# Start addresses of the on-chip buffers: from multiples of 32 bytes to multiples of 64

## The chip, the cores and the metric

The kernel runs on one core of a Trainium2 chip. A core has five engines that work side by side: TensorE (PE in the profile, with its weight loads apart as PEld), VectorE (DVE), ScalarE (ACT), GpSimd (POOL) and SyncE (SP), which here only issues transfers. The engines read and write SBUF, a memory of 128 partitions in which a tensor takes the same byte range of every partition; TensorE writes its products to PSUM. An "address" below is the byte offset in a partition at which a tensor begins.

The metric is the device time of one execution in microseconds (us), as the median of several runs. Lower is better.

## The reference, cut to what matters

Sixteen batches of 512 tokens, 512 wide, go through two layers, each around a residual. All is float32.

```
x = x + xattn(ctx, layernorm(x))
  xattn: z = layernorm(ctx @ W_in + b_in)                      # 77 rows a batch
         h = (silu(pe @ Wp1 + bp1) @ Wp2 + bp2) * window       # a filter of 1024 rows
         c = convolution of h with z along the sequence, 512 outputs of 1024
         xr = ffn(x, W1a 512x1024, W1b 1024x512, silu)
         y  = ffn(xr * c, W2a 512x1024, W2b 1024x512, silu)
x = x + ffn2(layernorm(x))
  ffn2:  scores = rows @ w_router; the best 256 of each batch's 512 rows
         h = gelu(rows @ W1 512x2048 + b1); update = sigmoid(score) * (h @ W2 2048x512 + b2)
         the updates are added to their rows
```

## The kernel before, in words

The program is written out engine by engine; order and waits on semaphores are fixed in the code. There is no scheduler. It has a setup (filter, context rows, spectra) and three stages, which the tensors' prefixes name:

- **A** (`af_`, `a_`): for each of 16 batches the first feed-forward network and the convolution, the latter as products of spectra on VectorE and an inverse transform on TensorE.
- **B** (`bf_`, `b_`): for each of 16 batches the second feed-forward network, then scores and ranks of the rows.
- **C** (`cf_`, `c_`): for each of 8 pairs of batches the third network, on the 2 x 256 chosen rows.

All three networks are one class, `Ffn`. Each float32 operand is held as a pair of halves, high and low (`h` and `l` in the names), whose sum is the number, and a product is three passes: high x high, low x high, high x low (`passes`). A step *f* handles 128 hidden columns for 512 rows. It is 12 matmuls of the **up product** (`up_product`, through `product` at L217: 4 chunks of the inner dimension x 3 passes, from `xT` and the first weights into `up`) and 12 of the **down product** (`down_product`, L729: 4 tiles of rows x 3 passes, from `hid` and the second weights into `acc`). Each of these 24 matmuls is 128x128 by 128x512, and each loads its own stationary operand first. In the up product the stationary operand is a slice of the weights and the moving one, 512 columns wide, is `xT`. In the down product the stationary operand is a slice of `hid` and the moving one is a row block of the second weights. Stages A and B have 16 x 8 steps each, C has 8 x 16: 128 steps and 3072 such matmuls a stage. `down_product` of step f-2 follows `up_product` of step f, so that ScalarE (L743, L747) and VectorE (L758) have more than a step's time to make `hid`.

Between batches TensorE transposes the next input (L737, operands `a_hat`, `b_hat`, `tokens`). In A it also makes the spectrum of the context rows (L1095, `a_zn` and `dft_z`) and the inverse transform (L217, `a_prh`, `a_prl` and `tables`; 24 matmuls a batch, of which `tables` is the stationary operand).

Tensors are put one behind the other. The allocator begins each at the next multiple of 32 bytes. `Place` holds a float32 and a split view of the same bytes, so it works out the address itself with the same rounding.

The addresses that result, for what TensorE reads (remainders of the address by 64 and by 128; "after" is the changed program, built):

| tensor | read as | before: by 64, by 128 | after: by 64, by 128 |
|---|---|---|---|
| `weights`, `spectra` (all weights but one) | both | 0, 64 | 0, 64 |
| `af_xT`, `af_hid`, `a_hat`, `a_zn`, `a_pr` | both | 0 (`af_xT` 0, `af_hid` 0 by 128) | 0 (`af_xT` 64, `af_hid` 64) |
| `tables`, `dft_z` | stationary | 32, 96 | 0, 0 |
| `set_hidden` (halves of the filter's hidden layer) | both | 32, 96 | 0, 0 |
| `bf_xT`, `bf_hid` | moving, stationary | 32, 32 | 0, 64 |
| `b_hat` | transposed | 32, 32 | 0, 64 |
| `c_w2h` (high half of C's second weights) | moving | 32, 32 | 0, 64 |
| `cf_xT`, `cf_hid` | moving, stationary | 32, 96 | 0, 0 |
| `tokens0` (C's input, transposed) | transposed | 32, 96 | 32, 96 |

Within a tensor every slice that a matmul reads begins a multiple of 512 bytes further on, apart from the context rows of the setup.

Of the kernel before, what the change touches and what calls it, by code (L numbers as in the profile page):

```python
# [26 lines left out]
F32 = mybir.dt.float32  # L27
F32R = mybir.dt.float32r
# [3 lines left out]
P = 128  # L32
# [30 lines left out]
class LayerNorm:  # L63
# [3 lines left out]
    def __init__(self, nc, sb, sem, name, const):  # L67
        self.nc, self.const = nc, const
        self.stats = sb(name + "_stats", [P, NT, 6])
        self.mv = sb(name + "_mv", [P, NT, 2])  # L70
        self.veps = sb(name + "_veps", [P, NT])
        self.rstd = sb(name + "_rstd", [P, NT])
        self.s_stats = sem(name + "_stats_done")
        self.s_seen = sem(name + "_stats_seen")
        self.s_mv = sem(name + "_mean_var_done")
        self.s_veps = sem(name + "_veps_done")
        self.s_rstd = sem(name + "_rstd_done")
        self.prod = sb(name + "_prod", [P, NT])
        self.shift = sb(name + "_shift", [P, NT])
        self.s_prod = sem(name + "_mean_times_rstd")  # L80
        self.s_shift = sem(name + "_shift_done")
# [141 lines left out]
    return flat[:, at:at + k * n].rearrange("p (k n) -> p k n", k=k)  # L223


class Place:


    def __init__(self, nc, ctx, name, n, at=None):
        if at is None:  # L230
            at = -(-nc.sbuf_base // 32) * 32
            self.split = ctx.enter_context(nc.sbuf_tensor(name, [P, n], F32R))
        else:
            self.split = nc.alloc_sbuf_tensor_at(name, [P, n], F32R, offset=at)
        self.raw = nc.alloc_sbuf_tensor_at(f"{name}_raw", [P, n], F32, offset=at)
        self.at = at
# [7 lines left out]
def setup(nc, T, weights, spectra, tables, fz, s_fz, b1, zhi, zlo, gpad, const, s_g2, X0, s_x0,  # L244
# [4 lines left out]
    with ExitStack() as ctx:  # L249
        ctx.enter_context(nc.cleanup_on_exit())  # L250
        def sb(n, shape, dt=F32):
            return ctx.enter_context(nc.sbuf_tensor(f"set_{n}", shape, dt))

        def sem(n):
            return nc.alloc_semaphore(name=f"set_{n}")
# [11 lines left out]
        w1, w2 = ffn_weights(weights)  # L267
        G1, G2 = (spectra.raw[:, n * 2 * NP * D:(n + 1) * 2 * NP * D] for n in range(2))
        g1c, be1c, b1c = (sb(n, [P, KC if n != "b1c" else NF]) for n in ("g1c", "be1c", "b1c"))
        m_wp1 = Halves(nc, sem, "wp1", T["Wp1"], *wp1)  # L270
        m_pet = Halves(nc, sem, "positions", T["peT"], *pet)
        m_wp2 = Halves(nc, sem, "wp2", T["Wp2"], *wp2)
        m_win = Halves(nc, sem, "w_in", T["W_in"], *win)
        m_ct = Halves(nc, sem, "context", T["ctxT"], *ct, parts=KC)
        m_dft = Halves(nc, sem, "dft_g", T["dft_g"], *dft)
        fz_lo = sb("dft_z_lo", [ZPH[0], 2, 2 * P])
        s_fraw, s_fhi, s_flo = sem("dft_z_loaded"), sem("dft_z_hi_done"), sem("dft_z_lo_done")
        m_inv = Halves(nc, sem, "dft_inv", T["dft_inv"], *inv)
# [5 lines left out]
        w2a = [place.raw[:, c * L:c * L + F] for c in (3, 4, KH + 3, KH + 4)]  # L284
        s_w2a = [sem(f"w2a_loaded{k}") for k in range(KC)]
        bp1 = sb("bp1", [P, KH])
        bp2 = sb("bp2", [P, D])
        negl = sb("negl", [P, L // P])
# [387 lines left out]
class Ffn:  # L676
# [3 lines left out]

    def __init__(self, nc, ctx, name, nf, func, w1, w2, b1):
        def sb(n, shape, dt=F32):
            return ctx.enter_context(nc.sbuf_tensor(f"{name}_{n}", shape, dt))

        def sem(n):
            return nc.alloc_semaphore(name=f"{name}_{n}")

        self.nc, self.nf, self.func, self.w1, self.w2, self.b1 = nc, nf, func, w1, w2, b1
        self.xT = [sb(f"xT{h}", [P, KC, 512], F32R) for h in "hl"]
        self.hid = [sb(f"hid{h}", [P, 2, 512], F32R) for h in "hl"]  # L690
        self.acc = [ctx.enter_context(nc.psum_tensor(f"{name}_acc{t}", [P, D], F32)) for t in range(NT)]
        self.up = [ctx.enter_context(nc.psum_tensor(f"{name}_up{t}", [P, 512], F32)) for t in range(2)]
        self.side = [ctx.enter_context(nc.psum_tensor(f"{name}_side{t}", [P, 512], F32)) for t in range(2)]
        self.s_up = sem("hidden_product_done")
        self.s_act = sem("hidden_act_done")
        self.s_hi = sem("hidden_hi_done")
        self.s_hid = sem("hidden_split_primed")
        self.s_down = sem("hidden_used_primed")
        self.s_acc = sem("outputs_free_primed")
        self.s_sum = sem("output_tile_summed")  # L700
        self.s_t = sem("transposed")
        self.s_thi = sem("transposed_hi_done")
        self.s_xT = sem("input_ready")
# [92 lines left out]
def stage_a(nc, T, weights, spectra, tables, fz, s_fz, b1, s_g2, X0, s_x0, X1, s_ys, zhi, zlo, y_dram, ident, const,  # L796
            next_w1, s_y0, ln0, bias_dram, s_bst, b_bias, s_bias_b):
    with ExitStack() as ctx:
        ctx.enter_context(nc.cleanup_on_exit())
        def sb(n, shape, dt=F32):  # L800
            return ctx.enter_context(nc.sbuf_tensor(f"a_{n}", shape, dt))

        def sem(n):
            return nc.alloc_semaphore(name=f"a_{n}")
# [6 lines left out]
        ffn = Ffn(nc, ctx, "af", NF, ACT.Silu, w1, w2, b1)  # L811
        X = [X0, X1]
        hat = sb("hat", [P, 2, D])
        b2 = sb("b2", [P, D])
        zn = sb("zn", [P, 2, D], F32R)
        zs = sb("zs", [P, 4, D])
        SLOTS = 4
# [454 lines left out]
def stage_b(nc, T, weights, m_w1, b1, cols, s_cols, bias, s_bias, next_w1, Y, s_ys, s_y0, s_sel, y_dram, out, xs_dram, ident, const, rk):  # L1272
    with ExitStack() as ctx:
        ctx.enter_context(nc.cleanup_on_exit())
        def sb(n, shape, dt=F32):
            return ctx.enter_context(nc.sbuf_tensor(f"b_{n}", shape, dt))

        def sem(n):
            return nc.alloc_semaphore(name=f"b_{n}")
# [1 line left out]
        m_w2 = Halves(nc, sem, "w2b", T["W2b"], *weights.halves(0, NF, D), parts=4)  # L1281
        ffn = Ffn(nc, ctx, "bf", NF, ACT.Silu, (m_w1.hi, m_w1.lo), (m_w2.hi, m_w2.lo), b1)
        X = sb("x", [P, NT, D])
        hat = sb("hat", [P, 2, D])
        b2 = sb("b2", [P, D])
        ln0 = LayerNorm(nc, sb, sem, "bln0", const)
        s_vec = sem("vectors_loaded")
# [220 lines left out]
def stage_c(nc, T, weights, spectra, m_w1, sel, s_sel, xs_dram, out, ident, rk):  # L1508
    with ExitStack() as ctx:  # L1509
        ctx.enter_context(nc.cleanup_on_exit())  # L1510
        def sb(n, shape, dt=F32):
            return ctx.enter_context(nc.sbuf_tensor(f"c_{n}", shape, dt))

        def sem(n):
            return nc.alloc_semaphore(name=f"c_{n}")

        w1 = [cut3(spectra.split, 0, KC, FM), cut3(weights.split, KC * FM, KC, FM)]
        w2 = [sb("w2h", [P, NFM, D], F32R), cut3(weights.split, 0, NFM, D)]
        m_w2 = Halves(nc, sem, "w2", T["W2"], *w2, cut3(weights.raw, 0, NFM, D), parts=8)
        b1 = sb("b1", [P, NFM])  # L1520
        ffn = Ffn(nc, ctx, "cf", NFM, ACT.Gelu_apprx_tanh, w1, w2, b1)
        upd = rk.x1
        b2 = sb("b2", [P, D])
        NR = NB * TOP // P
        meta = sb("meta", [P, NB, 2, 2])
# [336 lines left out]
```

How the kernel before makes its waits and increments, by code:

```python
    def dve(self, dve, x, n):  # L83
        for t in range(NT):
            self.nc.vector.bn_stats(self.stats[:, t, :], x[:, t, :]).then_inc(self.s_stats, 1)
        dve.wait_ge(self.s_stats, NT * n + NT)
        dve.sem_inc(self.s_seen, 1)
        for t in range(NT):
            self.nc.vector.bn_aggr(self.mv[:, t, :], self.stats[:, t, :]).then_inc(self.s_mv, 1)
# [1 line left out]
    def pool(self, pool, n, shift=False):  # L92
        pool.wait_ge(self.s_mv, NT * n + NT)
        self.nc.gpsimd.tensor_tensor(self.veps[:, :], self.mv[:, :, 1], self.const[:, 1, :],
                                     ALU.add).then_inc(self.s_veps, 1)
        pool.wait_ge(self.s_veps, n + 1)
        self.nc.gpsimd.tensor_tensor(self.rstd[:, :], self.veps[:, :], self.const[:, 0, :],
                                     ALU.pow).then_inc(self.s_rstd, 1)
        if shift:
            pool.wait_ge(self.s_rstd, n + 1)
            self.nc.gpsimd.tensor_tensor(self.prod[:, :], self.mv[:, :, 0], self.rstd[:, :], ALU.mult)\
                .then_inc(self.s_prod, 1)
            pool.wait_ge(self.s_prod, n + 1)
            self.nc.gpsimd.tensor_tensor(self.shift[:, :], self.const[:, 2, :], self.prod[:, :],
                                         ALU.subtract).then_inc(self.s_shift, 1)
# [22 lines left out]
    def dve(self, dve, x, n, tiles):  # L129
        for t in tiles:
            self.nc.vector.bn_stats(self.stats[:, t, :], x[:, t, :]).then_inc(self.s_stats, 1)
        dve.wait_ge(self.s_stats, NT * n + tiles[-1] + 1)
        dve.sem_inc(self.s_seen, 1)
```

## Time and profile before

| | |
|---|---|
| three timed runs | 2584.87, 2586.45, 2586.42 us; median 2586.42 |
| the profiled execution, its own time | 2586.97 us |
| its span, first to last instruction | 2585.2 us |
| what lies around the span | 1.8 us |
| mean granted TensorE clock | 0.984 of full speed |
| instructions | 30818, of them 10706 matmuls with 10706 weight loads |
| TensorE (PE) busy | 2452.8 us, 95% |
| VectorE busy | 1485.1 us, 57% |
| ScalarE busy | 951.1 us, 37% |
| GpSimd busy | 542.0 us, 21% |

How to read it: the span is one execution. "Busy" is the union of an engine's instructions. Matmuls overlap, and their ends are modelled. So the duration of one, near 395 ns for 128x512, is not its share of the time; the distance from one start to the next is, near 232 ns. The timeline gives starts to 0.01 us, and so a step's length, from the first matmul of an up product to the first of the next, can be read from two rows.

### The profile page before, as it was taken

To read this page: it belongs to the slowest core of one execution; us is meant where nothing else is said; L and a number is where in the kernel's file an instruction comes from. 1 tells how busy PE (TensorE), PEld (TensorE's weight loads), DVE (VectorE), ACT (ScalarE), POOL (GpSimd) and SP (SyncE) were. 2 spreads that over 40 slices of the span, in tenths; PEclk is the share of its full clock that TensorE was granted. 3 is DMA by queue.
4 is the path that set the end of the run, shared out by engine and by line. 5 is a ranking of instruction groups with operands and counts; after the bars stand their busy time and mean duration, and the time that the engine had idled before them with its cause. 6 is when DMAs were issued, how large, how long until landed. Compare 5 with 4: busy or idle time off the path is not lost. (4 is left out here: it accounts for less than half of the span.)

```text
span 2585.2 us, 30818 instructions
## 1 busy us (share of the span) xinstructions
PE 2452.8 (95%) x10706; PEld 1957.4 (76%) x10706; DVE 1485.1 (57%) x2671; ACT 951.1 (37%) x1540; POOL 542.0 (21%) x588
## 2 busy tenths in 40 slices
PE   6889999999999999799999999999899999999997
PEld 4467777777777777677787787877678888888886
DVE  7568888888888888366666666665541211211111
ACT  4444444444444443333333333333342222222222
POOL 3211211221211220233344344333010000000000
PEclk9989999999999999899999999999899999999999
DMA  4721111111111111512222222222211110110111
GB/s 175 239 65 41 51 62 48 40 40 40 49 62 48 40 40 39 188 66 98 82 85 94 85 94 84 87 101 87 102 50 17 32 33 0 32 32 4 29 17 17
DMA packets 87745, 167.55 MB, mean 65 GB/s; under 512 B 13796, under 2 KB 14284, under 8 KB 87302
## 3 DMA queue, kind: packets, MB, share of 16 engines
q1 hardware_dynamic: 77958, 141.55, 16.0%
q0 software_dynamic: 9728, 25.24, 4.3%
q8 instruction: 34, 0.56, 0.1%
q14 instruction: 25, 0.20, 0.0%
HBM read 97.18 MB, written 66.28 MB: 63 GB/s over the span
## 5 line engine op out<-in xcount | busy, mean ns | idle before, releaser
L758 DVE TENSOR_TENSOR cf_hidl<-cf_up,cf_hidh 128x512 fp32r<-128x512 f32 x128 | 88.5, 692 | 553.4 <-ACT cf_hidh L747 553.4
L729 PE MATMUL bf_acc<-weights,bf_hidh 128*128 128x512 f32 x1024 | 346.6, 400 | 1.2 <-DVE weights L194 1.2
L729 PE MATMUL af_acc<-weights,af_hidh 128*128 128x512 f32 x1024 | 343.3, 397 | 0.0
L217 PE MATMUL bf_up<-bf_xTh,spectra 128*128 128x512 f32 x1024 | 323.8, 397 | 1.5 <-issue 1.5
L217 PE MATMUL af_up<-af_xTh,weights 128*128 128x512 f32 x1024 | 322.5, 396 | 0.0
L217 PEld LDWEIGHTS bf_up<-bf_xTh,spectra 128*128 128x128 f32 x1024 | 193.5, 189 | 49.4 <-issue 1.8
L1012 DVE TENSOR_TENSOR a_ta<-a_ta,a_tb 128x512 f32<-128x512 f32 x288 | 229.0, 795 | 2.2
L217 PEld LDWEIGHTS af_up<-af_xTh,weights 128*128 128x128 f32 x1024 | 193.0, 188 | 46.6
L729 PEld LDWEIGHTS bf_acc<-weights,bf_hidh 128*128 128x128 f32 x1024 | 192.7, 188 | 45.8 <-DVE weights L194 1.4
L729 PEld LDWEIGHTS af_acc<-weights,af_hidh 128*128 128x128 f32 x1024 | 192.7, 188 | 43.9
L758 DVE TENSOR_TENSOR bf_hidl<-bf_up,bf_hidh 128x512 fp32r<-128x512 f32 x128 | 88.0, 688 | 214.7 <-ACT bf_hidh L747 214.7
L217 PE MATMUL cf_up<-cf_xTh,spectra 128*128 128x512 f32 x512 | 202.9, 396 | 1.5 <-issue 1.5
L217 PE MATMUL bf_up<-bf_xTl,spectra 128*128 128x512 f32 x512 | 203.9, 398 | 0.0
L729 PE MATMUL cf_acc<-c_w2h,cf_hidh 128*128 128x512 f32 x512 | 202.7, 396 | 1.2 <-DVE weights L194 1.2
L217 PE MATMUL cf_up<-cf_xTh,weights 128*128 128x512 f32 x512 | 203.6, 398 | 0.0
L217 PE MATMUL cf_up<-cf_xTl,spectra 128*128 128x512 f32 x512 | 203.2, 397 | 0.0
L217 PE MATMUL af_up<-af_xTl,weights 128*128 128x512 f32 x512 | 202.7, 396 | 0.0
L729 PE MATMUL bf_acc<-weights,bf_hidl 128*128 128x512 f32 x512 | 202.3, 395 | 0.0
L729 PE MATMUL af_acc<-weights,af_hidl 128*128 128x512 f32 x512 | 201.9, 394 | 0.0
L729 PE MATMUL cf_acc<-weights,cf_hidh 128*128 128x512 f32 x512 | 201.8, 394 | 0.0
L729 PE MATMUL cf_acc<-c_w2h,cf_hidl 128*128 128x512 f32 x512 | 201.2, 393 | 0.0
L1008 DVE TENSOR_TENSOR a_tb<-spectra_raw,a_zs 128x512 f32<-128x512 f32 x288 | 191.9, 685 | 1.1
(166 smaller groups left out, 4084.1 us busy)
## 6 DMA issues: line engine op xcount, KB each, us to landing
y_mid<-tokens SPq DMA_DIRECT2D x32, 512.0 KB, 4.0
tokens<-y_mid SPq DMA_DIRECT2D x16, 1024.0 KB, 7.8
b_x<-in_x SPq DMA_DIRECT2D x16, 1024.0 KB, 5.6
out<-rk_u SPq DMA_DIRECT2D x16, 1024.0 KB, 4.3
tokens<-in_x SPq DMA_DIRECT2D x30, 512.0 KB, 7.1
tokens<-rows_by_rank SPq DMA_DIRECT2D x16, 512.0 KB, 4.3
weights_raw<-in_W SPq DMA_DIRECT2D x4, 1024.0 KB, 13.5
weights_raw<-in_W SPq DMA_DIRECT2D x8, 512.0 KB, 9.5
```

The source lines that it names most:

```text
L217: last = pe.matmul(out, a, b, start=(n == 0), stop=(n == len(pairs) - 1))
L729: last = pe.matmul(self.acc[t][:, :], a, b, start=(f == 0 and n == 0), stop=(f == self.nf - 1 and n == 2), skip_group_check=True)
L758: self.nc.vector.tensor_tensor(self.hid[1][:, f % 2, :], self.up[f % 2][:, :], self.hid[0][:, f % 2, :].bitcast(F32), ALU.subtract)\
L1008: nc.vector.tensor_tensor(out, G[n % 2][:, p // 2, p % 2, n // 2, :], zs[:, n, :], ALU.mult)\
L1012: nc.vector.tensor_tensor(acc, acc, term, ALU.add).then_inc(s_pc, 1)
```

## The change

A helper `on_line` looks at where the next tensor would begin, at a multiple of 32 bytes. If that is no multiple of 64, it first allocates a gap of 32 bytes a partition. The local `sb` of the setup, of the class `Ffn` and of the three stages now go through it, and so does `Place`. The allocations made by the enclosing `program` itself (the transposes' unit matrix, the columns, `a_b1`, the layer norm of stage A and the buffers of the ranking, `rk_`) go on as before, and so do the token buffers at the top of SBUF. The list of instructions of every engine, their order, shapes and waits, are the same in both programs; only addresses differ, and the line numbers are 10 higher from `Ffn` on.

```diff
+LINE = 64
+
+
+def on_line(nc, ctx, name, shape, dt=F32):
+
+    if -(-nc.sbuf_base // 32) * 32 % LINE:
+        ctx.enter_context(nc.sbuf_tensor(name + "_gap", [P, 32], mybir.dt.uint8))
+    return ctx.enter_context(nc.sbuf_tensor(name, shape, dt))
+
+
 class Place:


     def __init__(self, nc, ctx, name, n, at=None):
         if at is None:
-            at = -(-nc.sbuf_base // 32) * 32
-            self.split = ctx.enter_context(nc.sbuf_tensor(name, [P, n], F32R))
+            at = -(-nc.sbuf_base // LINE) * LINE
+            self.split = on_line(nc, ctx, name, [P, n], F32R)
         else:
...
         def sb(n, shape, dt=F32):
-            return ctx.enter_context(nc.sbuf_tensor(f"set_{n}", shape, dt))
+            return on_line(nc, ctx, f"set_{n}", shape, dt)
...
         def sb(n, shape, dt=F32):
-            return ctx.enter_context(nc.sbuf_tensor(f"{name}_{n}", shape, dt))
+            return on_line(nc, ctx, f"{name}_{n}", shape, dt)
...
         def sb(n, shape, dt=F32):
-            return ctx.enter_context(nc.sbuf_tensor(f"a_{n}", shape, dt))
+            return on_line(nc, ctx, f"a_{n}", shape, dt)
```

The last of these edits stands in the same form in stages B (`b_`) and C (`c_`).

## Rows read from the trace of the kernel before

**Rows 1.** The page: busy time, share, instructions; in 40 slices granted clock.

```profile
PE 2452.8 (95%) x10706; PEld 1957.4 (76%) x10706; DVE 1485.1 (57%) x2671; ACT 951.1 (37%) x1540; POOL 542.0 (21%) x588
...
PEclk9989999999999999899999999999899999999999
```

**Rows 2.** Waits of PE, longest first: who for whom, us in total, times, longest.

```profile
PE af_side L737 <- ACT a_conv L944: 26.8, 15, 1.8
PE bf_side L737 <- ACT b_hat L1361: 11.7, 1, 11.7
PE bf_side L1268 <- DVE spectra_raw L1214: 11.4, 14, 1.5
PE set_ps L217 <- DVE set_network L194: 9.7, 1, 9.7
```

**Rows 3.** Timeline of PE in stage A, two steps: start us, us, what.

```profile
388.21 0.63 PE L217 MATMUL af_up<-af_xTh,weights 128*128 128x512 f32 x2
...
391.01 0.40 PE L729 MATMUL af_acc<-weights,af_hidh 128*128 128x512 f32 x1
...
393.77 0.63 PE L217 MATMUL af_up<-af_xTh,weights 128*128 128x512 f32 x2
...
396.57 0.40 PE L729 MATMUL af_acc<-weights,af_hidh 128*128 128x512 f32 x1
...
399.37 0.63 PE L217 MATMUL af_up<-af_xTh,weights 128*128 128x512 f32 x2
```

**Rows 4.** Timeline of PE in stage B, two steps, and one later.

```profile
1502.32 0.63 PE L217 MATMUL bf_up<-bf_xTh,spectra 128*128 128x512 f32 x2
...
1505.13 0.40 PE L729 MATMUL bf_acc<-weights,bf_hidh 128*128 128x512 f32 x1
...
1507.94 0.63 PE L217 MATMUL bf_up<-bf_xTh,spectra 128*128 128x512 f32 x2
...
1510.74 0.39 PE L729 MATMUL bf_acc<-weights,bf_hidh 128*128 128x512 f32 x1
...
1513.54 0.63 PE L217 MATMUL bf_up<-bf_xTh,spectra 128*128 128x512 f32 x2
...
1520.35 0.62 PE L217 MATMUL bf_up<-bf_xTh,spectra 128*128 128x512 f32 x2
...
1525.93 0.40 PE L217 MATMUL bf_up<-bf_xTh,spectra 128*128 128x512 f32 x1
```

**Rows 5.** Timeline of PE in stage C, a step, and six later.

```profile
2044.27 0.40 PE L217 MATMUL cf_up<-cf_xTh,spectra 128*128 128x512 f32 x1
...
2047.07 0.39 PE L729 MATMUL cf_acc<-c_w2h,cf_hidh 128*128 128x512 f32 x1
...
2049.85 0.40 PE L217 MATMUL cf_up<-cf_xTh,spectra 128*128 128x512 f32 x1
...
2083.29 0.40 PE L217 MATMUL cf_up<-cf_xTh,spectra 128*128 128x512 f32 x1
```

**Rows 6.** Down products by group: xcount | busy us, mean ns | idle before.

```profile
L729 PE MATMUL bf_acc<-weights,bf_hidh 128*128 128x512 f32 x1024 | 346.6, 400 | 1.2 <-DVE weights L194 1.2
L729 PE MATMUL af_acc<-weights,af_hidh 128*128 128x512 f32 x1024 | 343.3, 397 | 0.0
...
L729 PE MATMUL bf_acc<-weights,bf_hidl 128*128 128x512 f32 x512 | 202.3, 395 | 0.0
L729 PE MATMUL af_acc<-weights,af_hidl 128*128 128x512 f32 x512 | 201.9, 394 | 0.0
```

**Rows 7.** Timeline of PE in stage A, inside an inverse transform.

```profile
430.41 0.63 PE L217 MATMUL af_side<-a_prh,tables 128*128 128x512 f32 x2
...
431.81 0.40 PE L217 MATMUL af_side<-a_prh,tables 128*128 128x512 f32 x1
```

**Rows 8.** Transposes by group: xcount | busy us, mean ns | idle before.

```profile
L737 PE MATMUL af_side<-ident,a_hat 128*128 128x128 f32 x256 | 35.8, 285 | 33.5 <-ACT a_conv L944 26.8 <-ACT a_hat L919 5.1 <-DVE af_xTl L772 1.6
L737 PE MATMUL bf_side<-ident,b_hat 128*128 128x128 f32 x256 | 35.0, 282 | 13.2 <-ACT b_hat L1361 11.7 <-DVE bf_xTl L772 1.5
```

More of the change, by code:

```diff
@@ L1275, in sb @@
         def sb(n, shape, dt=F32):
-            return ctx.enter_context(nc.sbuf_tensor(f"b_{n}", shape, dt))
+            return on_line(nc, ctx, f"b_{n}", shape, dt)
         def sem(n):
@@ L1511, in sb @@
         def sb(n, shape, dt=F32):
-            return ctx.enter_context(nc.sbuf_tensor(f"c_{n}", shape, dt))
+            return on_line(nc, ctx, f"c_{n}", shape, dt)
         def sem(n):
```

## The prediction

> **What bounds the kernel now.** I read the page's first two parts first. TensorE is busy for 95% of the span, and no other engine over 57%; the granted clock is at 9 tenths or more in nearly all slices, which is the level of 2.4 GHz [rows 1]. Then the waits of TensorE: the longest four groups add up to 60 us out of 2585 [rows 2], all at the seams between batches or stages. So in the steady steps TensorE waits for nobody, and a step's length is 24 times the distance between two matmul starts. Whatever changes that distance goes straight into the time; whatever changes a DVE, ACT or DMA duration by a little does not.
>
> Next I read the timeline for the length of a step, in each stage.
> - Stage A: 388.21 to 399.37 is two steps, 11.16 us, so 5.58 a step, or 232.5 ns a matmul. The two steps differ: 5.56 and 5.60 [rows 3].
> - Stage B: 1502.32 to 1513.54 is two steps, 11.22 us, and 1520.35 to 1525.93 one of 5.58; the three give 5.60, or 233.3 ns [rows 4].
> - Stage C: 2044.27 to 2083.29 is seven steps (one and six), 39.02 us, so 5.574, or 232.3 ns [rows 5].
>
> That is what makes this case readable: the trace of before already holds the experiment. In stage A all that the step's matmuls read begins at multiples of 64 bytes. In stage B `bf_xT` and `bf_hid` lie 32 beside; in stage C `cf_xT`, `cf_hid` and `c_w2h` do. Shapes, passes and order are the same in all three.
>
> **The change part by part.** It removes and adds no instruction and no wait, and moves none on any queue. Only addresses change, so every term is a number of matmuls by a difference of pace. I split a step into its halves.
>
> Down products. Stage B: 1505.13 to 1507.94 is 2.81 us and 1510.74 to 1513.54 is 2.80 [rows 4]. Stage A: 2.76 (391.01 to 393.77) and 2.80 (396.57 to 399.37), mean 2.78 [rows 3]. Stage C: 2.78 (2047.07 to 2049.85) [rows 5]. So B is slower by 0.025 us per 12 matmuls, 2.1 ns each. The groups say the same: mean durations in B are 400 and 395 ns (1024 and 512 of them), weighted 398.3; in A 397 and 394, weighted 396.0; 2.3 ns apart [rows 6]. In B the stationary operand `bf_hid` is off by 32 and the moving weights are not. If the start is the reason, B falls to A's pace: 1536 x 2.3 ns = 3.5 us. Bounds: nothing, if the reason is another, and 1536 x 3.8 ns = 5.8 us, if all of B's down products go at A's quicker half-step (2.76 against 2.805). I take 3.5.
>
> Stage C's down products have `cf_hid` off by 32 as well, and `c_w2h` too, yet they run at A's 2.78. So a start beside the 64 costs nothing there by itself, and I take 0 for C. This row speaks against the whole idea: either the misfit between the two operands of one matmul is what costs (B has one off and one on; two of C's three passes have both off), or B is slow for a reason that has nothing to do with the start.
>
> Up products. The moving `xT` is off in B and C and on in A. Their halves take 2.81 and 2.80 in B [rows 4], 2.80 and 2.80 in A [rows 3], 2.80 in C [rows 5]. I take 0. The rows round to 0.01 us, so up to 0.8 ns a matmul can hide there: 3072 x 0.8 = 2.5 us at most for both stages.
>
> Inverse transforms, 16 x 24 = 384 matmuls whose stationary `tables` is off: 430.41 to 431.81 is six matmuls, 233.3 ns each [rows 7], against 231.7 in A's down products (2.78 / 12). That is 1.6 ns, 0.6 us; bounds 0 and 0.9 (at B's 2.3 ns). The 64 spectrum matmuls with `dft_z` and about 190 in the setup that read `set_hidden` or its like: at 2.3 ns no more than 0.6 us; I take 0.2.
>
> Transposes: `b_hat` goes from off to on, `a_hat` is on in both. B's have a mean of 282 ns, A's 285 [rows 8]: the one that is off is no slower, so 0.
>
> DVE, ACT, POOL and the transfers see new addresses too. Whatever that does to them is covered: hidden values are made two half-steps ahead, and the seam waits hang on chains of many instructions. At 1% of the 60 us of waits this is 0.6 us either way, which goes into the range only.
>
> Stage A's tensors move by 64 bytes, from remainder 0 to 64 by 128. Taken at 0; it is the slower rival below.
>
> The sum: 3.5 + 0.6 + 0.2 = 4.3 us. Against the profiled execution, 2586.97 us (span 2585.2 and 1.8 around it), that makes 2582.7. The profiled one lies 0.55 above the median of the timed runs, 2586.42, so the timed median should be 2582.1.
>
> By the row, B is slower than A. The Trainium skill (SBUF — State Buffer, Specifications) has lines of 16 bytes in SBUF: reads within a line are at full pace, and crossing into a new one can cost. A start at a multiple of 32 is on such a line already, so by that rule the change gives nothing and the time stays at 2586.4. C's down products agree with it, B's do not; which of them it is only the run can tell. It is the first rival, priced there from rows.
>
> **The rivals.**
> 1. *The start doesn't matter.* For it: C's down products and both up products show no difference between on and off. Against: B's down products, and nothing else in the rows that would make them slower, since TensorE doesn't wait within a step. All terms are 0: 2586.4, give or take 1.
> 2. *It matters more than I can see.* A and C have the same pace only by accident, and a fully aligned B and C would run their up products at what the quicker down products reach, 2.76 for 12 in place of 2.80. That is 0.04 x 256 = 10.2 us at most; half of it, with the 4.3 above, gives a gain of 9.4: 2577.0. For it: step lengths vary between 5.56 and 5.62 [rows 3, 4] with no wait to explain it, so something about reads does cost. Against: stage A has every start on a multiple of 64, and its up products take 2.80 like the others.
> 3. *Slower: stage A loses its quick half-step.* Of A's two steps one has a down half of 2.76 and the other of 2.80; some pattern of reads picks them, and it may hang on the remainder by 128, which goes from 0 to 64 for `af_xT` and `af_hid` while the weights stay at 64. If all of A's steps became like B's longest, 5.62 (1502.32 to 1507.94) for 5.58, that is 0.04 x 128 = 5.1 us; if C's `c_w2h` did the same to its down products, 0.025 x 128 = 3.2 more. With B's gain of 3.5 kept the whole is +4.8: 2591.2; without C, +1.6. It decides from the point at which A's mean step exceeds 5.61 us, where its loss (0.034 x 128) eats the 4.3. Against: B's steps are already the slow ones and have no remainder in common with the A to come.
> 4. *A large gain*, by which the time above the columns' own (about 19 of 232 ns, if 512 columns take 213 at 2.4 GHz) came from the starts. Stage A excludes it: its starts are all on, and it shows 232.5 ns [rows 3].
>
> **How the numbers follow.** Forecast (B's down products fall to A's pace): 0.45. Rival 1: 0.27. Rival 2: 0.18. Rival 3: 0.10. Rival 4: none. About 0.2%, 5.2 us, is what can be told from no change here; the threshold is 2581.2 below and 2591.6 above. The forecast lies at 2582.1 with a spread of 2 us or so, so a third of it, 0.15, falls under the threshold. With all of rival 2 that makes faster 0.34. Slower needs rival 3 in full, or drift: 0.07. The rest, 0.59, is within. The range from 2575.5 to 2588.0 leaves out the far end of rival 2 (0.08) and most of rival 3 (0.09). The forecast's own range is 2579.5 to 2584.5.
>
> **What the profile after would show.** Starts of stage B's steps 5.58 us apart on average and not 5.60, with the down halves at 2.78; group means of `bf_acc` at 397 and 394. Stages A and C as before, at 5.58 and 5.574. The inverse transform's six matmuls at 1.39 us. The same waits at the seams. The forecast is wrong if B's step stays at 5.60 (rival 1), if up products fall below 2.80 in B or C (rival 2), or if A's mean step moves by more than 0.01 either way, which would mean that the remainder by 128, and not that by 64, counts.

## The result, and the profile after

The change makes the kernel faster by four times what was forecast: 2567.82 us against 2586.43, medians of four runs each, ratio 0.9927 with a 95% interval of 0.9910 to 0.9944. The forecast was 2582.1, with a range that went down to 2575.5. And most of the gain is in another stage than the one forecast.

The span of the profiled execution falls from 2585.2 to 2567.5 us. The page's busy line (columns as in [rows 1]) shows that the other engines did the same work in the same time, and only PE is busy for less:

```profile
span 2567.5 us, 30818 instructions
...
PE 2429.3 (95%) x10706; PEld 1955.5 (76%) x10706; DVE 1483.9 (58%) x2671; ACT 951.2 (37%) x1540; POOL 541.7 (21%) x588
```

The timeline of PE in stage A after, the counterpart of [rows 3]:

```profile
379.37 0.61 PE L217 MATMUL af_up<-af_xTh,weights 128*128 128x512 f32 x2
...
382.09 0.39 PE L739 MATMUL af_acc<-weights,af_hidh 128*128 128x512 f32 x1
...
384.81 0.61 PE L217 MATMUL af_up<-af_xTh,weights 128*128 128x512 f32 x2
...
401.13 0.61 PE L217 MATMUL af_up<-af_xTh,weights 128*128 128x512 f32 x2
```

From 379.37 to 401.13 is four steps, 21.76 us, so 5.44 a step, all alike, with halves of 2.72. Before it was 5.58, halves of 2.76 to 2.80. 128 steps x 0.14 = 17.9 us. Not all of it reaches the time. The starts of each stage's first up product (the views of the tiles `af_up`, `bf_up` and `cf_up`) cut the span into stages:

| us | before | after | difference |
|---|---|---|---|
| setup, up to A's first up product | 148.1 | 148.5 | +0.4 |
| stage A | 908.0 | 893.3 | -14.7 |
| stage B | 784.1 | 781.3 | -2.8 |
| stage C and the end | 745.0 | 744.4 | -0.6 |

So stage A carries 14.7 of the 17.7 us by which the span falls. A difference of 2 us in a stage can come from one execution to the next: stage B takes 781.3 us here and 779.3 in a kernel below in which it has the same addresses (`e2_a_64_further_still`). Yet no tensor of A's network changed its remainder by 64. They only moved on by 64 bytes.

Stage B after, the counterpart of [rows 4], and stage C, of [rows 5]:

```profile
1485.46 0.63 PE L217 MATMUL bf_up<-bf_xTh,spectra 128*128 128x512 f32 x2
...
1496.65 0.63 PE L217 MATMUL bf_up<-bf_xTh,spectra 128*128 128x512 f32 x2
...
2049.59 0.39 PE L217 MATMUL cf_up<-cf_xTh,spectra 128*128 128x512 f32 x1
...
2088.60 0.39 PE L217 MATMUL cf_up<-cf_xTh,spectra 128*128 128x512 f32 x1
```

B's two steps take 11.19 us, 5.595 each against 5.60; C's seven take 39.01 against 39.02. These are the stages whose operands were brought from 32 beside a multiple of 64 onto one, and they gain little. These two steps of B are no full measure: over all of B's steps in which TensorE does nothing else (49 in either trace), the mean falls from 5.601 to 5.587 us, 1.8 us for 128 steps; C's stays at 5.57. The groups, the counterpart of [rows 6], say it in one view: 398 and 395 ns in B for 400 and 395, but 392 and 390 in A for 397 and 394.

```profile
L739 PE MATMUL bf_acc<-weights,bf_hidh 128*128 128x512 f32 x1024 | 345.4, 398 | 1.2 <-DVE weights L194 1.2
L739 PE MATMUL af_acc<-weights,af_hidh 128*128 128x512 f32 x1024 | 338.9, 392 | 0.0
...
L739 PE MATMUL bf_acc<-weights,bf_hidl 128*128 128x512 f32 x512 | 202.2, 395 | 0.0
...
L739 PE MATMUL af_acc<-weights,af_hidl 128*128 128x512 f32 x512 | 199.5, 390 | 0.0
```

By these means B would still give 2.0 us for its down products (1536 x 1.3 ns), but the modelled ends of matmuls are in them: the starts give its down half 2.795 for 2.800, 0.7 us.

A part of what the steps gain is waited away at the seams. In stage A the inverse transform now waits 7.1 us for the copied spectra `a_zs`, where it waited 4.5 before; in the setup the wait for the halves of the filter's pieces is 7.5 for 5.2, and that for `set_hidden` at L532 8.6 for 9.4. The waits of PE after (compare [rows 2]):

```profile
PE af_side L747 <- ACT a_conv L954: 26.8, 15, 1.8
PE bf_side L747 <- ACT b_hat L1371: 12.4, 1, 12.4
PE bf_side L1278 <- DVE spectra_raw L1224: 11.7, 14, 1.5
...
PE set_ps L217 <- DVE set_hidden L614: 7.5, 5, 2.5
PE af_side L217 <- ACT a_zs L940: 7.1, 15, 0.5
```

Before, the last of these read:

```profile
PE af_side L217 <- ACT a_zs L930: 4.5, 15, 0.3
```

### The profile page after: what moved, and what is told of

It is laid out like the page before. It is cut to its first block and busy times, and to the rows that moved or that the text cites. A ratio compares the mean times of both kernels' runs of the same rounds, so it can differ in the third digit from the quotient of the medians.

```text
span 2567.5 us, 30818 instructions
## 1 busy us (share of the span) xinstructions
PE 2429.3 (95%) x10706; PEld 1955.5 (76%) x10706; DVE 1483.9 (58%) x2671; ACT 951.2 (37%) x1540; POOL 541.7 (21%) x588
## 5 line engine op out<-in xcount | busy, mean ns | idle before, releaser
L217 PE MATMUL af_up<-af_xTh,weights 128*128 128x512 f32 x1024 | 316.5, 391 | 0.0
L1022 DVE TENSOR_TENSOR a_ta<-a_ta,a_tb 128x512 f32<-128x512 f32 x288 | 228.7, 794 | 2.2
```

Of the source, the lines that this page charges most:

```text
L217: last = pe.matmul(out, a, b, start=(n == 0), stop=(n == len(pairs) - 1))
L1022: nc.vector.tensor_tensor(acc, acc, term, ALU.add).then_inc(s_pc, 1)
```

## The experiments

Two theories stood against each other. **Theory 64**, the idea behind both the change and my forecast: a read that begins off a multiple of 64 bytes costs. **Theory D**: what counts is the distance between the starts of the moving and the stationary operand, by some larger power of two. Weights and spectra lie at remainder 192 by 256 and by 512; after the change A's tensors do too, and before they lay at 128. A third, **theory R**, took the moving operand's own remainder.

**A map of both starts**, one tensor filled and matmuls alone:

```diff
+CONDITIONS = [(s, m) for s in range(0, 512, 32) for m in range(0, 512, 32)]
+COUNT = 16
...
+        sts = {s: fill[:, s // 4:s // 4 + P] for s, m in CONDITIONS}
+        mvs = {m: fill[:, (16384 + m) // 4:(16384 + m) // 4 + 512] for s, m in CONDITIONS}
...
+            for n, (s, m) in enumerate(CONDITIONS):
+                for k in range(COUNT):
+                    last = pe.matmul(ps[n % 2][:, :], sts[s], mvs[m], start=(k == 0), stop=(k == COUNT - 1))
```

> This kernel leaves the whole computation out. It fills one tensor, then runs 256 groups of 16 matmuls (split float32, 128x128 stationary by 128x512 moving, each with its own weight load), one group for each pair of remainders by 512 of the stationary and the moving operand's start, both in steps of 32. Theory 64 (a start off a multiple of 64 costs): the groups with both starts at a multiple of 64 run at about 227 ns a matmul, as stage A after, and every other group at 232 to 234. Theory D (the distance between the two starts counts, by 256 or 512): about 227 ns where both remainders are equal, wherever they lie, and 231 to 234 elsewhere. Theory R (the moving operand's own remainder counts): the pace follows the column and not the row of the map.

Its timeline, one row a group of 16. The first row is stationary 32, moving 32, and the moving start grows by 32 from row to row:

```profile
77.80 3.79 PE L49 MATMUL acc_y<-fill 128*128 128x512 f32 x16
81.43 3.90 PE L49 MATMUL acc_x<-fill 128*128 128x512 f32 x16
85.17 3.83 PE L49 MATMUL acc_y<-fill 128*128 128x512 f32 x16
88.84 3.89 PE L49 MATMUL acc_x<-fill 128*128 128x512 f32 x16
...
107.49 3.79 PE L49 MATMUL acc_y<-fill 128*128 128x512 f32 x16
111.12 3.90 PE L49 MATMUL acc_x<-fill 128*128 128x512 f32 x16
```

From start to start: 3.63 us for distance 0 (226.9 ns a matmul, with the first of the group), 3.74 for 32, 3.67 for 64; eight rows on, at distance 256, 3.63 again. Both starts of the first row are off every multiple of 64, and it is as fast as any. Over the whole map, from the fourth to the last start of each group, the pace depends on the difference alone (moving less stationary, by 256):

| distance | 0 | 32 | 64 | 96 | 128 | 160 | 192 | 224 |
|---|---|---|---|---|---|---|---|---|
| ns a matmul | 226.7 | 233.3 | 228.9 | 233.3 | 233.3 | 234.2 | 233.3 | 233.0 |

Each value holds in all 16 rows of the map to 0.3 ns, but for the first few groups of some rows (off by up to 1.8) and the very first of all, with TensorE just started (292). Theory 64 and theory R fall, D stands, with a period of 256.

**Stage A moved alone**, in the kernel before:

```diff
+        ctx.enter_context(nc.sbuf_tensor("a_move", [P, 64], mybir.dt.uint8))
         ffn = Ffn(nc, ctx, "af", NF, ACT.Silu, w1, w2, b1)
```

> The kernel before with one gap of 64 bytes ahead of stage A's own tensors (af_, a_): they get the addresses that they have after the change; tables, dft_z, the setup, B and C stay where they were. Every tensor's remainder by 64 is as before. Theory 64: nothing changes, 2586 us, and A's steps stay at 5.56 and 5.60. Theory D or R: stage A's steps fall to 5.44, and about 17 of the 18.6 us gained are there, 2569 us.

2573.77 us, ratio to before 0.9954 (0.9937 to 0.9971), span 2572.2. Without any tensor's remainder by 64 touched, 13.0 of the 17.7 us of span are there. Its steps in A:

```profile
382.88 0.39 PE L729 MATMUL af_acc<-weights,af_hidh 128*128 128x512 f32 x1
...
385.60 0.62 PE L217 MATMUL af_up<-af_xTh,weights 128*128 128x512 f32 x2
...
388.32 0.39 PE L729 MATMUL af_acc<-weights,af_hidh 128*128 128x512 f32 x1
...
391.04 0.62 PE L217 MATMUL af_up<-af_xTh,weights 128*128 128x512 f32 x2
```

Halves of 2.72, as after. The time came out some 5 us above what I expected: I had given A 17 of the 18.6 us. The 4.7 us of span that it lacks against the changed kernel can be placed by the same cut into stages: 2.5 in stage A, 1.5 in B, 0.7 in the setup and C together, none of them far above the 2 us by which two executions can differ. What the pace shows is firmer. In stage A the inverse transforms account for 1.7 of it. Their distance (moving `a_pr` less stationary `tables`) is 96 here and 64 in the changed kernel, and the pace within them, as the median over all 32 products, is 233.6 ns here and 229.2 there.

**Stage A 64 bytes further still**, in the changed kernel: the same gap, and every start stays a multiple of 64.

> The changed kernel with a further gap of 64 bytes ahead of stage A's own tensors, so that they begin at remainder 256 by 512 and not 192; all are multiples of 64 as before. Theory 64: 2568 us, as after. Theory D or R: stage A loses its pace of 5.44 a step and goes back to 5.56 to 5.60: 2584 to 2586 us.

2580.8 us, ratio 0.9984 (0.9974 to 0.9993) where the changed kernel has 0.9927: 15 us of the gain are gone (0.0057 x 2586), by moving from one multiple of 64 to the next.

```profile
384.53 0.62 PE L217 MATMUL af_up<-af_xTh,weights 128*128 128x512 f32 x2
...
387.29 0.39 PE L739 MATMUL af_acc<-weights,af_hidh 128*128 128x512 f32 x1
...
390.09 0.62 PE L217 MATMUL af_up<-af_xTh,weights 128*128 128x512 f32 x2
```

The up half takes 2.76, the down half 2.80. The map says why these two differ: the up product now has distance 64 (moving `af_xT` at 0, weights at 192), the down product 192 (moving weights at 192, stationary `af_hid` at 0).

**B and C brought to distance 0 as well**, in the changed kernel:

```diff
+        ctx.enter_context(nc.sbuf_tensor("b_move", [P, 384], mybir.dt.uint8))
         ffn = Ffn(nc, ctx, "bf", NF, ACT.Silu, (m_w1.hi, m_w1.lo), (m_w2.hi, m_w2.lo), b1)
...
+        ctx.enter_context(nc.sbuf_tensor("c_move", [P, 384], mybir.dt.uint8))
         w2 = [sb("w2h", [P, NFM, D], F32R), cut3(weights.split, 0, NFM, D)]
...
+        ctx.enter_context(nc.sbuf_tensor("c_move2", [P, 448], mybir.dt.uint8))
         ffn = Ffn(nc, ctx, "cf", NFM, ACT.Gelu_apprx_tanh, w1, w2, b1)
```

> The changed kernel with gaps ahead of stage B's network (384 bytes), of c_w2h (384) and of stage C's network (448), so that bf_xT, bf_hid, c_w2h, cf_xT and cf_hid all begin at remainder 192 by 512, as weights and spectra do and as stage A's tensors do after the change. Theory 64: 2568 us, B's step at 5.59 and C's at 5.57. Theory D: both fall to 5.44; 0.15 x 128 + 0.13 x 128 = 36 us less, about 2532 us. Theory R the same.

2538.36 us, ratio to before 0.9815 (0.9799 to 0.9831). Its steps in B and in C:

```profile
1480.34 0.62 PE L217 MATMUL bf_up<-bf_xTh,spectra 128*128 128x512 f32 x2
...
1485.78 0.62 PE L217 MATMUL bf_up<-bf_xTh,spectra 128*128 128x512 f32 x2
...
2040.14 0.39 PE L217 MATMUL cf_up<-cf_xTh,spectra 128*128 128x512 f32 x1
...
2067.34 0.39 PE L217 MATMUL cf_up<-cf_xTh,spectra 128*128 128x512 f32 x1
```

5.44 in B, and 27.20 for five in C, 5.44 each. By the steps read here that is 128 x 0.155 + 128 x 0.133 = 36.9 us less than after, of which 29.5 arrived. A part of the rest is seen in one wait. In B TensorE waits for the scores that VectorE makes, 14 times, and reaches that wait earlier now:

```profile
PE bf_side L1278 <- DVE spectra_raw L1224: 17.1, 14, 1.5
```

17.1 us where after has 11.7: 5.4 us are given back there. The other 2 us are not traced.

**A finer and a wider map**, groups of 24 with the same matmul.

> Leaves the whole computation out, as the map by 512 did; groups of 24 matmuls. Theory D, as the first map has it: what counts is the distance (moving start less stationary start) by 256, 226.7 ns at 0. Groups 1 to 64: stationary at 0, moving at 0 to 252 in steps of 4: 226.7 at 0, 228.9 at 64, the levels between them somewhere from 226 to 235; a value under 226 would be a better distance than 0. Groups 65 to 96: moving at multiples of 256 up to 8 KB: 226.7 throughout; 97 to 128, the same plus 64: 228.9 throughout. If banks or larger blocks count as well, some of these rise. Then four patterns in turn, 16 groups: matmuls that alternate between (stationary 0, moving 128) and (128, 0). If the distance that counts is that to the stationary operand of the next matmul, which is loaded meanwhile, these run at 226.7 and the ones that alternate (0, 0) and (128, 128) at 233.3; if it is the matmul's own, the other way round. The same with 160. Last, four patterns of three passes as in the real products, with distances 64, 64, 192 and 0: 228.9, 228.9, 233.3, 226.7 if nothing else counts.

Moving starts at multiples of 256 up to 8 KB: 226.6 ns in all 32 groups. The same plus 64: 228.7 to 228.8 in all 32. So no larger block counts. In steps of 4 bytes the values go up and down between 226.6 and 240.0 (distances 20, 132 and 196) without a pattern that I can name; some, like 28 or 60, reach 226.7, and none is below 226.6. Distance 0 is as good as any. The patterns of three passes gave 228.7, 228.7, 233.3 and 227.4, where the map has 228.9, 228.9, 233.3 and 226.7. The last one is no misfit of the settled pace: this pattern always follows the one with distance 192, its first ten intervals are 224 to 236 ns, 230.9 on average, and the rest 226.7. So the pace of distance 0 can take some ten matmuls to come after others.

Two groups at distance 0, which begin at 460.73 and 466.17 us, take 5.44 us for 24:

```profile
460.73 5.60 PE L54 MATMUL acc_x<-fill 128*128 128x512 f32 x24
466.17 5.60 PE L54 MATMUL acc_y<-fill 128*128 128x512 f32 x24
```

The alternating pairs were meant to tell a matmul's own stationary operand from the next one's. At a jump of 128 the pattern with own distance 0 took 228.3 and the one with distance 0 to the next 230.2; at 160 it was 233.9 and 230.0. Neither theory gave these.

**Own or next**, the same question with seven jumps:

```diff
+CONDITIONS = [[(q * n % 256, (q * n + own) % 256) for n in range(8)]
+              for q in (32, 64, 96, 128, 160, 192, 224) for own in (0, q)] * 4
```

> Leaves the whole computation out, as the maps did; 56 groups of 40 matmuls. In each group both starts move on by q bytes from one matmul to the next (modulo 256), for q = 32, 64, 96, 128, 160, 192, 224 in turn. In the first group of each pair a matmul's own two starts are equal, and its moving start lies q below the stationary start of the next matmul; in the second group its own distance is q and that to the next stationary operand is 0. Theory own: the first group of each pair runs at 226.7 ns, the second at the map's value for q (233.3, 228.9, 233.3, 233.3, 234.2, 233.3, 233.0). Theory next (the load of the next stationary operand goes on beside this matmul): the second group of each pair runs at 226.7, the first at the map's value for 256 - q (233.0, 233.3, 234.2, 233.3, 233.3, 228.9, 233.3). Neither: the jump of the moving start counts too, and both lie between, as 228.3 and 230.2 at a jump of 128 did.

| jump q | 32 | 64 | 96 | 128 | 160 | 192 | 224 |
|---|---|---|---|---|---|---|---|
| own distance 0 | 232.5 | 230.8 | 229.2 | 228.3 | 235.2 | 231.7 | 232.5 |
| distance to the next 0 | 230.8 | 231.7 | 229.2 | 230.0 | 230.6 | 233.0 | 230.8 |

None reaches 226.7. Neither theory holds: the pace needs both distances, or the jump of the moving start has a price of its own. This stays open. For the steps of this kernel it doesn't matter, since the remainders by 256 are constant from matmul to matmul once all of them are equal.

**One rule for all tensors** that go through the helper and take 512 bytes or more a partition: remainder 192 by 256, and, in a second kernel, 224. `n` is the number of elements a partition:

```diff
-LINE = 64
+LINE, REST = 256, 192
...
-    if -(-nc.sbuf_base // 32) * 32 % LINE:
-        ctx.enter_context(nc.sbuf_tensor(name + "_gap", [P, 32], mybir.dt.uint8))
+    base = -(-nc.sbuf_base // 32) * 32
+    if n * 4 >= 512 and base % LINE != REST:
+        ctx.enter_context(nc.sbuf_tensor(name + "_gap", [P, (REST - base) % LINE], mybir.dt.uint8))
...
-            at = -(-nc.sbuf_base // LINE) * LINE
+            at = -(-nc.sbuf_base // 32) * 32
+            at += (REST - at) % LINE
```

> The changed kernel with another rule for a start: every tensor of 512 bytes or more a partition that goes through the helper, and every Place, begins at remainder 192 by 256, which is where weights and spectra lie anyway. Against the run with B and C at 192 it also brings tables, dft_z, set_hidden and the rest of the setup there. Theory D: the three networks at 5.44 a step as there, and 384 inverse products at 226.7 in place of about 229.3 (1.0 us), the setup's hidden products 0.4 us: 1 to 2 us below 2538.4, about 2537. Theory 64: 2568.

> The same rule with remainder 224 by 256, so that every operand of TensorE, weights and spectra too, lies 32 beside a multiple of 64, and all distances stay 0. Theory D: the same as with remainder 192, about 2537 us, steps of 5.44 in all three stages. Theory 64: the worst that can be, no less than 2586 us. Anything between would show that the absolute start has a share.

2539.93 us, ratio 0.9823 (0.9806 to 0.9839), span 2536.1; and 2541.02 us, ratio 0.9826 (0.9809 to 0.9842), span 2537.7. The two and the kernel with B and C moved can't be told apart (their intervals overlap), so the 1 to 2 us expected of `tables` and the setup are not shown in the time. In the trace their pace did fall: with remainder 192 the inverse transforms run at 226.8 ns (229.2 after the change) and the setup's products of `set_network` and `set_hidden` at 226.9 (228.9), some 1.2 us together. Something took as much back. The first up product behind each pair of spectrum matmuls needs 2.76 us where the changed kernel has 2.73, though its own distance is 0 in both:

```profile
362.49 0.63 PE L217 MATMUL af_up<-af_xTh,weights 128*128 128x512 f32 x2
...
365.25 0.63 PE L1110 MATMUL af_side<-a_zn,dft_z 114*128 114x512 f32 x2
```

There are 32 such products, at 230.7 ns a matmul for 227.2 (medians), which makes 1.3 us. Their intervals have the same form as the slow start in the finer map (236, 224, 231 ns in turn, and 227 after some ten). What decides how long the slow start lasts stays open.

The kernel with remainder 224 is the sharpest test of the idea behind the change. Every operand of the three networks' products, weights included, lies 32 beside a multiple of 64 (the transposes' unit matrix and the tokens stay where they were), and the kernel is 26 us faster than the changed one by its ratio (0.9826 against 0.9927, or 0.0101 x 2586). Its steps in A and B:

```profile
384.38 0.62 PE L217 MATMUL af_up<-af_xTh,weights 128*128 128x512 f32 x2
...
389.82 0.62 PE L217 MATMUL af_up<-af_xTh,weights 128*128 128x512 f32 x2
...
1483.47 0.62 PE L217 MATMUL bf_up<-bf_xTh,spectra 128*128 128x512 f32 x2
...
1488.91 0.62 PE L217 MATMUL bf_up<-bf_xTh,spectra 128*128 128x512 f32 x2
```

## Why the prediction was wrong

With the map in hand the steps can be set against the addresses. Distances are moving less stationary, by 256, for the up product and the down product; "map" is the mean of their values.

| stage | up | down | map, ns | measured step / 24, ns |
|---|---|---|---|---|
| A before | 192 | 64 | 231.1 | 232.5 |
| A after | 0 | 0 | 226.7 | 226.7 |
| A, 64 further still | 64 | 192 | 231.1 | 231.7 |
| B before | 96 | 160 | 233.8 | 233.3 |
| B after | 128 | 128 | 233.3 | 233.1 |
| C before | 160 | 192, 192, 96 | 233.8 | 232.3 |
| C after | 192 | 192, 192, 64 | 232.6 | 232.2 |

The map comes within 1.5 ns of every row. Of the differences it has those to distance 0 in B (6.6 ns, measured 6.4) and C (5.9, measured 5.5). A's gain is larger than the map has it (5.8 measured, 4.4 by the map), and the 1.2 ns that it gives C by the change itself were not there (0.1). So a matmul's own distance is not the whole of it where distances are not 0; what else counts is open, as in the last map.

- **What bounds the kernel, and that a difference of pace goes straight into the time**: right in the main. It is why 64 bytes of gap are worth 15 us of stage A. Some of the difference is waited away at the seams, 2.6 us more at `a_zs` here and 5.4 at the scores with B and C moved; the sum had no term for that.
- **"The trace of before already holds the experiment"**: the step that failed. I took stage A as the aligned one and so as the pace that full alignment gives. It was aligned by 64 and still had distances of 192 and 64. So its 232.5 ns was no floor: with both distances 0 the same stage runs at 226.7. A comparison of three stages that differ in several remainders at once can't name the one that counts, and I had tabled the remainders by 64 and 128 only.
- **"Stage A's tensors move by 64 bytes ... Taken at 0"**: this term measured 17.9 us by the steps, and stage A became 14.7 us shorter. It was put at nothing and was by far the largest.
- **Down products of B, 3.5 us**: they gave 0.7 us (2.795 for 2.800 us a half-step, the mean over B's steps). Their distance went from 160 to 128, between two slow values. That B's down products were slower than A's was read rightly, but it was taken as the price of a start, when A's pace was that of distance 64 and B's that of 160. The up half gave 1.1 us more, from 96 to 128, where the map has nothing.
- **C at 0**: right in size (5.573 us a step for 5.574). The remark made there, that "the misfit between the two operands of one matmul is what costs", was the right lead. I let it decide nothing.
- **Inverse transforms 0.6, setup 0.2**: too small, by the traces. The inverse transforms went from 233.4 to 229.2 ns, 384 x 4.2 = 1.6 us, as their distance went from 32 to 64 (the map: 233.3 and 228.9); the setup's 120 products of `set_network` and `set_hidden` from 233.3 to 228.9, 0.5 us, as theirs went from 224 to 64. Again it is the distance that tells, and not the start of `tables`.
- **Rival 2 (more than I can see)** had the sign and not the place: it put the gain in B's and C's up products, which stayed at 2.79 and 2.80. **Rival 3** had the place and the variable, the larger remainder of A's tensors, and the wrong sign. Its own evidence, that A's two half-steps differ by 0.04 with no wait between them [rows 3], was evidence that A could also gain. It deserved a twin on the fast side.
- **Rival 4** excluded a large gain because "its starts are all on". That exclusion took for granted what was to be shown.
- The sentence on the 16-byte lines of the Trainium skill (SBUF — State Buffer, Specifications) gave no change for a start at a multiple of 32. For the start by itself the runs agree: with all distances 0, remainders 192 and 224 give 5.44 us a step alike. The page speaks of lines within one operand and not of the distance between two, which moves the pace by up to 7.5 ns in 226.7 in steps of 32 bytes.

The sign that I named for being wrong came: A's mean step moved by more than 0.01. What I had said that it would mean, that the remainder by 128 counts, was not so either.

## What to carry to other kernels

Where TensorE runs split float32 matmuls of 512 columns back to back, put all its operands, moving and stationary, at the same remainder by 256; which remainder is of no account. It cost some hundreds of bytes of gaps a partition here and took 1.8% off a kernel that was 95% TensorE. Both were shown for this one form of matmul, each with a weight load of its own. And when a layout change alters one remainder, write down all of them, by every power of two up to a few hundred bytes, before taking one stage as the control for another; where equal instructions without waits show two paces in the trace, the faster one may not be the floor either.

## What the runs showed of the hardware

- The time from one start to the next, for matmuls of 128x128 by 128x512 in split float32, each with its own weight load, lies between 226.7 and 234.2 ns according to the distance of the two operands' addresses in steps of 32 bytes, with period 256, and goes up to 240.0 in steps of 4.
- It is independent of the absolute start: 226.7 with both at 32, and in the whole kernel with all at 224.
- Multiples of 256 up to 8 KB between them change nothing (226.6).
- With all distances at 0 the three stages, with different functions and loads on the other engines, run at the same 5.44 us for 24 matmuls. In stage A VectorE is busy for 21.40 of the 21.76 us from 379.37 to 401.13; in the finer map VectorE and ScalarE are idle from 460.73 to 466.17, and 24 matmuls take 5.44 us as well. So what the other engines do adds less than 0.01 us to a steady step.
- Behind slower matmuls the pace of distance 0 can take some ten matmuls to come: 230.9 ns over the first ten intervals and 226.7 from there, behind a group with distance 192.
